# The sum of squares of a layer norm, computed by ScalarE instead of VectorE, ahead of attention and a feed-forward layer

### What is the reference?

```python
def _layernorm(x, axis=-1, eps=1e-5):
    m = jnp.mean(x, axis=axis, keepdims=True)
    v = jnp.var(x, axis=axis, keepdims=True)
    return (x - m) / jnp.sqrt(v + eps)
...
    x = L0_attn_x                       # (4, 2048, 2048) float32
    xn = _layernorm(x, axis=-1)
    x = x + attention(xn, Wq, Wk, Wv, Wo, ...) + lora_ffn(xn, W1, W2, W3, ...)
```

### Which lines change?

ScalarE computes the sum of squares with a Square activation that accumulates, as its first operation on each tile. VectorE keeps the sum of the row and waits for ScalarE's sum of squares before the variance.

```diff
+            lnc = ac_c.n
+
             @blk.vector
...
                     _w(v, d_x[sl], 16 * (t // 2 + 1))
-                    _inc(v.scalar_tensor_tensor(sqs[:, :], xin[sl][:, :], 1.0, xin[sl][:, :],
-                                                ALU.mult, ALU.mult, accum_out=st[:, 1:2]), ve_s)
                     _inc(v.tensor_scalar(sms[:, :], xin[sl][:, :], 1.0, 0.0, ALU.mult,
                                          ALU.add, accum_out=st[:, 0:1]), ve_s)
                     _w(v, ve_s, ve_s.n)
                     v.tensor_scalar(st[:, 2:3], st[:, 0:1], 1.0 / D, None, ALU.mult)
+                    _w(v, ac_c, lnc + t + 1)
                     _w(v, ve_s, _inc(v.tensor_scalar(st[:, 3:4], st[:, 1:2], 1.0 / D,
                                                      EPS, ALU.mult, ALU.add), ve_s))
...
             @blk.scalar
...
                     st = lst[sl]
+                    _w(sc, d_x[sl], 16 * (t // 2 + 1))
+                    _inc(sc.activation(sqs[:, :], xin[sl][:, :], AF.Square,
+                                       bias=0.0, scale=1.0, accum_out=st[:, 1:2]), ac_c)
                     _w(sc, ve_a, lnv + t * 2 + 1)
                     _inc(sc.activation(st[:, 6:7], st[:, 5:6], AF.Sqrt, bias=0.0, scale=1.0),
                          ac_a)
```

### Where does the old version spend its time?

How to read it: one execution, slowest core, us unless ns; L and a number is a source line. 1 busy time by engine, 2 the same in 40 slices (tenths; PEclk the granted TensorE clock), 3 DMA queues, 4 the chain that set the end, 5 groups by cost and what they waited for, 6 DMA issues and landing times. The chain is left out here.

```text
span 3119.7 us, 38704 instructions; the slowest of 8 cores (3091.0 to 3119.7 us)
## 1 busy us (share of the span) xinstructions
PE 2552.4 (82%) x13656; PEld 1289.5 (41%) x13656; DVE 1596.2 (51%) x2956; ACT 577.9 (19%) x934; POOL 204.9 (7%) x210
## 2 busy tenths in 40 slices
PE   1366676666794599999999999999999999999994
PEld 1255564444341244444444444444444444444432
DVE  7466638888103254544536354544446354544433
ACT  2100007777310011110202011110202011110200
POOL 0000000000000101010101001010101001010000
PEclk9999997787896799999999999999999999999996
DMA  4634200000532745361717344352626344352405
GB/s 136 135 41 52 31 21 1 1 1 1 68 42 40 83 46 63 29 76 16 87 20 77 46 46 57 35 70 22 79 30 75 47 46 59 33 69 24 55 1 216
DMA packets 305294, 162.05 MB, mean 52 GB/s; under 512 B 233674, under 2 KB 293458, under 8 KB 301010
## 3 DMA queue, kind: packets, MB, share of 16 engines
q0 software_dynamic: 299616, 123.25, 33.8%
q1 hardware_dynamic: 5490, 36.32, 3.3%
HBM read 274.41 MB, written 8.39 MB: 91 GB/s over the span
## 5 line engine op out<-in xcount | busy, mean ns | idle before, releaser
L1123 PE MATMUL pfa<-big 128*128 128x512 bf16 x2432 | 629.2, 383 | 26.0 <-DVE a2acc L1144 26.0
L1155 DVE TENSOR_TENSOR sumT<-pfa,sumT 128x512 bf16<-128x512 f32 x448 | 310.0, 692 | 525.4 <-PE pfa L1123 461.2
L1017 PE MATMUL pfa<-xnTo,w1b 128*128 128x512 bf16 x1792 | 407.3, 380 | 52.1 <-DMA w3b<-w3t 31.0
L1020 PE MATMUL pfa<-xnTo,w3b 128*128 128x512 bf16 x1792 | 405.1, 379 | 0.0
L1078 DVE TENSOR_TENSOR x1sb<-pfa,b1sb 128x512 f32<-128x512 f32 x224 | 153.8, 687 | 488.3 <-ACT b3sb L1047 481.7
L1123 PEld LDWEIGHTS pfa<-big 128*128 128x128 bf16 x2432 | 239.5, 99 | 321.9 <-issue 42.3
L1123 PE MATMUL pfa<-big,w2x 128*128 128x512 bf16 x1152 | 347.5, 384 | 17.1 <-DVE a2acc L1144 11.8
L1017 PEld LDWEIGHTS pfa<-xnTo,w1b 128*128 128x128 bf16 x1792 | 174.9, 98 | 268.5 <-issue 61.6
L1020 PEld LDWEIGHTS pfa<-xnTo,w3b 128*128 128x128 bf16 x1792 | 175.3, 98 | 211.4
L1053 ACT ACTIVATE s1sb<-x1sb 128x512 f32<-128x512 f32 x224 | 141.5, 632 | 556.7 <-DVE x3sb L1083 556.7
L413 PE MATMUL pq<-wr,xnTo 128*128 128x256 bf16 x1536 | 182.7, 274 | 28.0 <-DMA wr<-wq 28.0
(11 more groups left out here) (131 smaller groups left out, 2235.7 us busy)
## 6 DMA issues: line engine op xcount, KB each, us to landing
w1b<-w1t POOLq DMA_DIRECT2D x56, 512.0 KB, 7.3
w3b<-w3t POOLq DMA_DIRECT2D x56, 512.0 KB, 9.4
big<-w2t POOLq DMA_DIRECT2D x19, 1024.0 KB, 13.3
xin<-xkv SPq DMA_DIRECT2D x13, 1024.0 KB, 5.9
w2x<-w2t POOLq DMA_DIRECT2D x9, 1024.0 KB, 10.8
wr<-wq POOLq DMA_DIRECT2D x8, 1024.0 KB, 10.3
wow<-wo POOLq DMA_DIRECT2D x8, 1024.0 KB, 9.5
xr<-xkv SPq DMA_DIRECT2D x8, 1024.0 KB, 8.2
```

The source lines that it names most:

```text
L1017: te.matmul(pfa[m % 2][:, :], w1b[sl][:, hh * 128:(hh + 1) * 128], xnTo_s(hh, tc), start=(hh == 0), stop=(hh == HT - 1))
L1020: ins = te.matmul(pfa[2 + m % 2][:, :], w3b[sl][:, hh * 128:(hh + 1) * 128], xnTo_s(hh, tc), start=(hh == 0), stop=(hh == HT - 1))
L1123: ins = te.matmul(pfa[gidx % 4][:, :], ap_[:, (j % 2) * D + h * 128:(j % 2) * D + (h + 1) * 128], x2v(k)[:, j * TOK + tc * 512:j * TOK + ( ...
L1155: _inc(v.tensor_tensor(dst, pfa[gidx % 4][:, :], dst, ALU.add), ve_b)
```

### How long did it take before?

| | |
|---|---|
| time, median of 2 runs | 3118.96 us (3118.88 to 3119.05) |
| time of the profiled execution | 3121.28 us |
| its span on the slowest core, core 2 | 3119.7 us |
| spans of the eight cores | 3091.0 to 3119.7 us |
| TensorE busy, share of the span | 82% |
| VectorE busy | 51% |
| ScalarE busy | 19% |
| VectorE busy from 40 to 60 us | 18.33 of 20 us |
| ScalarE busy from 40 to 60 us | 6.59 of 20 us |

### What happened to the run time?

Faster: a run takes 0.71% less time than it did.

The changed kernel took 3104.00 us, the median of all 29 runs, against 3120.36 us for the kernel before, the median of 28. The ratio of the two kernels is 0.9929, with a 95% interval of 0.9914 to 0.9943: faster by 22 us, between 18 and 27.

The account below looks back on a forecast made before the run. VectorE was taken to bound the first 112 us, then a loop through ScalarE of 6.0 us, 6.1 us with slower loads. Twelve periods save 15.5 us, the first tile perhaps 1 us more: 3103 us, between 3095 and 3113 us.

Parts of the forecast that it names:

- VectorE sets the pace: Block ln, first 112 us: a tile every 7.26 us, 2.28 us of it the sum of squares; ScalarE busy a third.
- a loop through ScalarE of 6.0 us: New period in ln: Square 2.1, normalisation 2.1, chain 1.6, hand-overs and accumulator reading 0.2 us.
- The two load buffers give nearly the same bound: In ln: landing 5.9 us, then Square, chain, normalisation; 11.7 us for two tiles, 5.9 us each.
- The first tile gains perhaps 1 us more: Start of ln: the table load moves ahead, beside VectorE's sum, for perhaps 1 us.
- the twelve periods: First to last normalisation in ln: from 88.8 to about 73 us, 15.5 us saved.
- The loads of the next block wait for the end of this one: After ln: the next block's loads wait for its end, so nearly all of the gain should reach the end.
- The rival, that Square and Sqrt need different activation tables: In ln: two 1.28 us table loads for each of 13 tiles, 33 us, time about 3136 us; 4 in 100.

### Why was the prediction right on the mechanism and short on the size?

**The main cause.** The kernel is faster because VectorE's order of work set the pace of the layer norm, and one of its two full passes over a tile left it. The mean period fell from 7.30 to 5.91 us, twelve of which are 16.6 us, and the first normalisation came 2.8 us earlier. Both halves were run alone. With the pass taken away from VectorE and done nowhere, the period was 5.76 us and the last normalisation 20.9 us earlier. With the Square on ScalarE and VectorE's passes left, the period was 7.23 us and the time the same (ratio 1.0001, 0.9989 to 1.0014).

**"VectorE sets the pace": right.** VectorE was busy for 18.33 of 20 us inside the block before, and in the steady state its sum of squares (at 62.73 us) began straight after its copy of the tile before, with no wait. The copy, on core 2 before:

```profile
61.59 1.23 DVE L243 COPY xnTo<-pt_ln 128x2048 bf16<-128x2048 bf16 x1
```

**"The 2.28 us that leave VectorE don't all show, because the work becomes a loop through ScalarE of 6.0 us": right, and 0.3 us too long.** With three load buffers, which take the loads out of the question, the changed kernel had a period of 5.73 us on every core. With the Square done twice on ScalarE it was 7.62 us, 1.89 us more, the whole of one pass. The prediction took 2.1 us for the Square, by the normalisation of the same tile, and added 0.2 us for hand-overs and for reading the accumulator. The trace has 1.89 us for the Square, and 1.80 us from its start to the reading of the accumulator, which is 0.19 us long. From start to start, on core 4 of the changed kernel, it is 2.11 us from the Square to VectorE's chain (53.32 to 55.43), 1.60 us for the chain (to 57.03) and 2.00 us for the normalisation (to 59.03), together 5.71 us; the next Square starts before the normalisation's 2.09 us are over. The Trainium skill, in "ScalarE: Activation LUTs", section "What ACT_TABLE_LOAD costs", gives 186 ns and 0.833 ns for each element to an activation with immediate scale and bias, and about 93 ns more for each operand that is a pointer. By an estimate from these figures the Square takes 1.892 us for 2048 elements and the normalisation, with two such operands, 2.078 us. This trace agrees (1.893 and 2.093 us).

**"The two load buffers give nearly the same bound": right, and worth testing.** The estimate was 5.9 us a tile, from a load's landing, Square, chain and normalisation over two buffers. With the sum of squares done nowhere and three load buffers the period was 5.01 us, which is VectorE's own order; with the two buffers it stayed at 5.76 us. So even with no Square on ScalarE the loop through the two buffers would have kept back 0.75 us of the 2.28 us, most of the 0.89 us that the changed kernel lacks. In the changed kernel the two loops are so near each other that a third buffer gives only 0.2 us a tile.

**"The first tile gains perhaps 1 us more": wrong in size, 2.8 us on the mean of eight cores.** This is the term of the sum that was most off. On the slowest core before, the first normalisation began 17.79 - 10.22 = 7.57 us after the first tile had been taken up; on the slowest core of the changed kernel it is 15.20 - 10.19 = 5.01 us. The path lost a pass of VectorE (2.2 us from start to start), and the table load of 1.28 us stopped waiting for VectorE. The path through ScalarE that replaced them, table load, Square and accumulator, runs beside the sum and ends 0.9 us after it: 2.2 + 1.28 - 0.9 = 2.6 us. The other 0.2 us of the mean are the first load, which landed that much earlier (VectorE started on it at 10.1 us against 10.3 us). The table load by itself is worth 1.3 us: when a Square was only added on ScalarE and VectorE kept both passes, the first normalisation started 1.2 us earlier, though the first load landed 0.2 us later. The prediction counted the table load only and treated the missing pass as part of the twelve periods, which begin after it.

**The sum.** Forecast was 15.5 + 1 = 16.5 us. Measured were 16.6 + 2.8 = 19.4 us at the last normalisation and 22 us in the time, with an interval of 18 to 27. So the mechanism was right and the forecast gain some 5 us too small: 2.9 us of that are in the two terms of the sum, the rest is no more than the interval leaves open. That the median of 3104.00 us lies next to the forecast of 3103 us is luck: by the ratio the time is 0.9929 x 3120.36 = 3098 us. Beside the first tile, the period of before was read from one core, the slowest (7.4 us), and that of after was rounded up for slower loads (6.1 us), which did not come: the mean of the cores' median landing times was 5.3 us before and 5.1 us after. On the mean of the cores the two periods are 7.30 and 5.91 us, a difference of 1.39 us where 1.3 us were taken.

**"The loads of the next block wait for the end of this one, so nearly all of it reaches the end": right.** From the first qkv matmul to the end of the span it is 2968.4 us before and 2967.4 us after, and between 2968.8 and 2972.5 us in the five variants that were run, whose qkv began anywhere from 108.0 to 139.2 us. The two without any sum of squares kept least of their lead to the end: 17.3 of 20.9 us with two load buffers, 24.6 of 28.6 us with three; nothing run here says why. The scatter of some us in these lengths also keeps the time from showing a difference like the 2.0 us by which a third load buffer brought the changed kernel's last normalisation forward.

**The rival, that Square and Sqrt need different activation tables, didn't occur.** The trace has one table load of 1.28 us in the block, before the first Square, and none between Square and Sqrt.

### What carries over to other kernels?

When a pass is moved from a busy engine to an idle one, draw the loop that a tile then goes through, both engines' work in program order and the return of the load buffer, and take the longest loop as the new period. Here 2.28 us taken off VectorE gave 1.39 us a tile, and deleting the work instead gave 1.53 us, because the loop through the load buffers came next. Count the first tile apart from the periods, since what is taken off its path comes on top, and read the period from several cores.

### What did the runs show of the hardware that wasn't expected?

The time for a load of 1 MB (128 x 2048 float32) to land differed from core to core in one execution, in two groups. With three buffers in the changed kernel the median was 4.8 to 5.1 us on four cores and 5.6 to 6.1 us on the other four. Both kinds of cores lie on either die. In the profiled execution of this kernel, and in that of the kernel without the sum of squares and with three buffers (4.8 to 5.2 us and 5.9 to 6.6 us), each of the pairs 0 and 1, 2 and 3, 4 and 5, 6 and 7 has one core of either kind, and the four cores with the slower loads have the four longest spans (3093.2 to 3099.6 us against 3072.8 to 3085.4 us in the changed kernel with three buffers, 3085.9 to 3092.8 us against 3063.1 to 3075.5 us in the other). Nothing run here says why. The longest landing among the thirteen loads of core 0 of the changed kernel with three buffers was 12.2 us, against 9.3 us on core 4 of the changed kernel, where two loads and not three go out together at the start:

```profile
DMA to landing us min/median/max: 5.8/6.1/12.2
```

That line is the answer of core 0 for the loads. ScalarE and VectorE reading the same tile at the same time hardly slowed each other: the sum took a median of 2.285 us beside the Square (core 4 of the changed kernel) and 2.276 us with no Square at all (core 4, sum of squares left out, three buffers). The Square took a median of 1.893 us beside the sum, and 1.894 us where it ran after the sum had ended (the second of two Squares, core 5).
